# Memory layer of an eight-layer network: pair rotation by a VectorE shuffle instead of a second projection

**Profile.** One profiled execution on the slowest core, in us unless ns is written; L12 is line 12 of the kernel. 1 busy time (PEld: TensorE's weight loads), 2 busy tenths in 40 slices (PEclk: granted clock), 3 DMA queues, 4 the chain that ended last, 5 costly groups with the idle time before them and its releaser, 6 DMA issues. The chain is left out here.

```text
span 3213.4 us, 83029 instructions
## 1 busy us (share of the span) xinstructions
PE 2555.3 (80%) x32464; PEld 1928.5 (60%) x32464; DVE 1777.8 (55%) x5798; ACT 1403.7 (44%) x3433; POOL 932.3 (29%) x936
## 2 busy tenths in 40 slices
PE   2359976779943899999999978578888989889776
PEld 1149863558831334444444447568888888888776
DVE  3553336643344655665555523367787777787532
ACT  1236552255531445453444536344444444444354
POOL 0015650026640000000000005434554544554345
PEclk9659997669975878897878868888999998998778
DMA  3001120001145111110101001200000000000012
GB/s 108 0 32 41 44 84 3 27 20 43 42 126 170 26 27 31 26 41 16 50 17 31 2 27 36 90 3 3 3 3 3 3 3 3 3 4 3 28 30 83
DMA packets 61331, 107.37 MB, mean 33 GB/s; under 512 B 14420, under 2 KB 33533, under 8 KB 58526
## 3 DMA queue, kind: packets, MB, share of 16 engines
q1 hardware_dynamic: 47134, 73.82, 7.7%
q0 software_dynamic: 13824, 28.34, 3.2%
HBM read 70.74 MB, written 35.18 MB: 33 GB/s over the span
## 5 line engine op out<-in xcount | busy, mean ns | idle before, releaser
L1211 ACT ACTIVATE ca_pt<-ca_ps 128x512 f32<-128x512 f32 (+3 forms) x768 | 353.5, 491 | 438.2 <-PE ca_ps L1298 287.9
L568 PE MATMUL ffn_ps<-ffn_xst,ffn_up_w 128*128 128x128 f32 x3456 | 430.9, 279 | 0.9 <-issue 0.9
L568 PEld LDWEIGHTS ffn_ps<-ffn_xst,ffn_up_w 128*128 128x128 f32 x3456 | 412.6, 196 | 2.0 <-issue 2.0
L409 POOL MEMSET ffn_later<- 128x128 f32 x4 | 0.8, 205 | 1249.1 <-POOLq L42 1249.1
L1410 DVE TENSOR_REDUCE ca_m_far<-ca_ps 128x1 f32<-128x128 f32 (+5 forms) x384 | 238.8, 622 | 170.4 <-PE ca_ps L1274 166.7
L682 DVE TENSOR_TENSOR ffn_hid<-ffn_sg,ffn_ps 128x512 f32<-128x512 f32 x216 | 148.6, 688 | 324.0 <-PE ffn_ps L568 266.3
L1651 ACT ACTIVATE im_pe_<-im_s,im_nm 128x32 f32<-128x32 f32 x512 | 158.1, 310 | 316.5 <-DVE im_nm L1809 316.5
L1274 PE MATMUL ca_ps<-ca_stacks 72*128 72x512 bf16 (+3 forms) x768 | 239.2, 380 | 57.9 <-DMA ca_stacks<-scratch_piece 36.9
L1609 POOL TENSOR_TENSOR im_rope_qk<-im_t 128x512 f32<-128x512 f32 x128 | 202.5, 1582 | 284.9 <-DVE im_t L1790 284.9
L440 POOL DMA_INDIRECT ffn_xs<-ffn_x,ffn_token_at x216 | 208.9, 967 | 254.1 <-DVE ffn_token_at L665 189.5
L445 POOL DMA_INDIRECT ffn_y<-ffn_ys,ffn_result_at x216 | 210.4, 974 | 217.7 <-DVE ffn_ys L688 185.2
(11 more groups left out here) (316 smaller groups left out, 5230.9 us busy)
## 6 DMA issues: line engine op xcount, KB each, us to landing
ca_stacks<-scratch_piece SPq DMA_DIRECT2D x96, 192.0 KB
ffn_got<-ffn_y SPq DMA_DIRECT2D x48, 256.0 KB, 5.7
ffn_x<-ffn_xn SPq DMA_DIRECT2D x32, 256.0 KB, 2.0
scratch_piece<-ca_piece SPq DMA_DIRECT2D x24, 256.0 KB, 2.9
w_w<-in_L_ffn_experts_w_dram SPq DMA_DIRECT2D x2, 2048.0 KB, 12.2
scratch_toeplitz<-scratch_bias SPq DMA_DIRECT2D x2, 2048.0 KB, 14.4
ffn_xs<-ffn_x,ffn_token_at POOLq DMA_INDIRECT x216
ffn_y<-ffn_ys,ffn_result_at POOLq DMA_INDIRECT x216
```

Source lines behind the costliest of these rows:

```text
L568: last = nc.tensor.matmul(ps[:, bank, j * P:j * P + P], up_w[:, n % WS, first + j * P:first + j * P + P], xst[:, n % 2, :], start=True, st ...
L1211: nc.scalar.activation(pt[:, i % 8, lo - c0:hi - c0], ps[:, tile_bank(i), lo - c0:hi - c0], ACT.Exp, scale=SCALE).then_inc(p_ready, 1)
```

**Timings so far.**

- median of 3 runs: 3214.54 us (3195.63 to 3217.96)
- profiled execution, its own time: 3215.93 us
- span of the profile: 3213.4 us
- granted TensorE clock, whole span: 0.843
- steps of the memory layer: 2112 to 3008 us of the span
- granted clock in four quarters of them: 0.92, 0.93, 0.92, 0.91
- ScalarE features, exponential and relu (L1643, L1644): 597 and 592 ns each, x128
- ScalarE copy of lifted values and turned keys (L1637): 583 ns, x128
- VectorE 512-column passes (L1786, L1790, L1791, L1796): 689, 684, 682 and 690 ns each, x128
- GpSimd sum of the rotation (L1609): 1582 ns, x128

**Computes.**

```python
def rope(t, pos):
    ...
    t2 = t.reshape(t.shape[:-1] + (d // 2, 2))
    rot = jnp.stack((-t2[..., 1], t2[..., 0]), axis=-1).reshape(t.shape)
    return t * cos + rot * sin
...
qkv = xn @ w_qkv
...
def step(carry, inp):
    mem, z = carry
    q_s, k_s, v_s, qn_s, kn_s = inp
    scores = jnp.einsum('bhnd,bhmd->bhnm', q_s, k_s) * SCALE
    scores = jnp.where(mask, scores, -jnp.inf)
    sdpa = jnp.einsum('bhnm,bhmd->bhnd', jax.nn.softmax(scores, axis=-1), v_s)
    sq = elu1(qn_s)
    num = jnp.einsum('bhnk,bhkv->bhnv', sq, mem)
    den = jnp.einsum('bhnk,bhk->bhn', sq, z)[..., None]
    mem_out = num / (den + 1e-06)
    out = beta * mem_out + (1.0 - beta) * sdpa
    sk = elu1(kn_s)
    prev_v = jnp.einsum('bhnk,bhkv->bhnv', sk, mem) / jnp.einsum('bhnk,bhk->bhn', sk, z)[..., None]
    mem = mem + jnp.einsum('bhnk,bhnv->bhkv', sk, v_s - prev_v)
    z = z + sk.sum(axis=2)
    return ((mem, z), out)
```

**Modification.** q and k are projected once, with the weights in their own order, into one bank (`b_qk`). VectorE swaps neighbouring partitions with a shuffle inside groups of 32 (`mates`), GpSimd multiplies that by the sine table, and the table is laid out for neighbouring pairs. VectorE's order in an iteration becomes memory sum, features, shuffle, cosine product. ScalarE copies the transposed softmax into the four diagonal blocks of a tile that GpSimd zeroed once. The softmax product moves to the bank that became free, and its waits move with it.

```diff
-        b_a, b_s, UP = ps[:, 2, :], ps[:, 3, :], 4
-        b_lift, b_out, b_pv = ps[:, UP, :], ps[:, UP + 1, 0:P], ps[:, UP + 3, 0:QH * D]
+        UP = 4
+        b_qk = ps[:, 2, :]
+        b_lift, b_out, b_pv = ps[:, UP, :], ps[:, UP + 1, 0:P], ps[:, 3, 0:QH * D]
...
             @block.sync
             def _(sp):
-                for i, m in enumerate((wq, wq_sw, wk, wk_sw)):
-                    sp.dma_start(w4[:, i], m.rearrange("d (n f) -> d n f", f=P)).then_inc(S["loaded"], 16)
+                for i, m in enumerate((wq, wk)):
+                    sp.dma_start(w2[:, i], m.rearrange("d (n f) -> d n f", f=P)).then_inc(S["loaded"], 16)
...
             @block.gpsimd
-                nc.gpsimd.memset(own[:], 0.0).then_inc(S["made"], 1)
-                for b in range(BATCH):
-                    pool.wait_ge(S["made"], 9 + b)
-                    nc.gpsimd.memset(own[SEG * b:SEG * b + SEG, b, :], 1.0).then_inc(S["made"], 1)
-                pool.wait_ge(S["made"], 13)
+                nc.gpsimd.memset(pt_e[:], 0.0).then_inc(S["made"], 1)
...
                 def project(k):
                     if k >= 2:
                         pool.wait_ge(S["recalled"], k - 1)
+                    pool.wait_ge(S["mates_ready"], k + 1)
+                    seg = lambda ap: ap.rearrange("p (n t) -> p n t", t=SEG)
+                    nc.gpsimd.tensor_tensor(seg(t2[:]), seg(mates[:]), bc(cs[:, 1, :], 4 * P // SEG), ALU.mult).then_inc(S["t2_ready"], 1)
                     pool.wait_ge(S["ab_used"], k + 1)
+                    pool.wait_ge(S["t2_ready"], k + 1)
                     nc.gpsimd.tensor_tensor(rope_qk[:, k % 2].rearrange("p a b -> p (a b)"), t1[:], t2[:], ALU.add).then_inc(S["rope_ready"], 1)
 
-                def recall(j):
-                    pool.wait_ge(S["pt_ready"], j + 1)
-                    if j >= 2:
-                        pool.wait_ge(S["pv_ready"], j - 1)
-                    shape = [P, QH, BATCH, SEG]
-                    nc.gpsimd.tensor_tensor(pt_e[:, j % 2], pt[:, j % 2].unsqueeze(2).to_broadcast(shape), own[:].unsqueeze(1).to_broadcast(shape), ALU.mult).then_inc(S["pte_ready"], 1)
-
-                walk(lift=lift, project=project, recall=recall)
+                walk(lift=lift, project=project)
...
             @block.scalar
+                def learn(j):
+
+                    act.wait_ge(S["pt_ready"], j + 1)
+                    if j >= 2:
+                        act.wait_ge(S["pv_ready"], j - 1)
+                    for b in range(BATCH):
+                        rows = slice(SEG * b, SEG * b + SEG)
+                        last = nc.scalar.activation(pt_e[rows, j % 2, :, b, :], pt[rows, j % 2], ACT.Copy)
+                    last.then_inc(S["pte_ready"], 1)
...
-                walk(lift=lift_out, project=project, recall=recall, turn=turn)
+                walk(lift=lift_out, project=project, learn=learn, recall=recall, turn=turn)
...
             @block.tensor
                     for i in range(2):
                         for n in range(PB):
                             c = (i * PB + n) * P
-                            nc.tensor.matmul(b_a[:, c:c + P], w4[:, 2 * i, q * PB + n, :], x, start=True, stop=True)
-                            last = nc.tensor.matmul(b_s[:, c:c + P], w4[:, 2 * i + 1, q * PB + n, :], x, start=True, stop=True)
+                            last = nc.tensor.matmul(b_qk[:, c:c + P], w2[:, i, q * PB + n, :], x, start=True, stop=True)
...
                     pe.wait_ge(S["lifted"], min(k + 1, N + 1))
                     if j:
                         pe.wait_ge(S["mem_ready"], j)
-                        pe.wait_ge(S["m2_ready"], j)
...
                 def weigh(j):
                     pe.wait_ge(S["pte_ready"], j + 1)
-                    pe.wait_ge(S["mem_ready"], j + 1)
+                    if j:
+                        pe.wait_ge(S["m2_ready"], j)
...
             @block.vector
                 def project(k):
                     seg = lambda ap: ap.rearrange("p (n t) -> p n t", t=SEG)
                     tab = lambda i: bc(cs[:, i, :], 4 * P // SEG)
-                    dve.wait_ge(S["proj_ready"], k + 1)
-                    if k:
-                        dve.wait_ge(S["rope_ready"], k)
-                    nc.vector.tensor_tensor(seg(t2[:]), seg(b_s), tab(1), ALU.mult)
                     if k >= 2:
                         remember(k - 2)
                     dve.wait_ge(S["er_ready"], k + 1)
-                    nc.vector.tensor_tensor(seg(t1[:]), seg(b_a), tab(0), ALU.mult).then_inc(S["ab_used"], 1)
                     nc.vector.scalar_tensor_tensor(el[:, k % 2].rearrange("p a b -> p (a b)"), ee[:], 1.0, rr[:], ALU.min, ALU.add).then_inc(S["el_ready"], 1)
+                    if k:
+                        dve.wait_ge(S["rope_ready"], k)
+                    nc.vector.stream_shuffle(mates[:], b_qk, [i ^ 1 for i in range(32)]).then_inc(S["mates_ready"], 1)
+                    nc.vector.tensor_tensor(seg(t1[:]), seg(b_qk), tab(0), ALU.mult).then_inc(S["ab_used"], 1)
```

More of the change, by code:

```diff
@@ L1460, in causal_layer, with memory_layer @@
         s.clear()
-def memory_layer(nc, g, wq, wq_sw, wk, wk_sw, wv, w_out, ln_g, ln_b, mem_beta, rope):
+def memory_layer(nc, g, wq, wk, wv, w_out, ln_g, ln_b, mem_beta, rope):
     H, D, SEG = 16, 64, 32
@@ L1478, in memory_layer @@
         norm = Norm(nc, g, s)
-        w4 = s.sb("w4", [P, 4, H // 2, P])
+        w2 = s.sb("w2", [P, 2, H // 2, P])
         wv_s = s.sb("wv", [P, H * D])
@@ L1488, in memory_layer @@
         ee, rr = s.sb("ee", [P, 4 * P]), s.sb("rr", [P, 4 * P])
+        mates = s.sb("mates", [P, 4 * P])
         t1, t2 = s.sb("t1", [P, 4 * P]), s.sb("t2", [P, 4 * P])
@@ L1498, in memory_layer @@
         pt_e = s.sb("pt_e", [P, 2, QH, BATCH, SEG])
-        own = s.sb("own", [P, BATCH, SEG])
         nm, sm, rs = s.sb("nm", [P, QH]), s.sb("sm", [P, 2, QH]), s.sb("rs", [P, 2, QH])
@@ L1511, in memory_layer @@
         names = ("loaded", "made", "g_ready", "setup", "xn_ready", "turned", "xt_ready", "proj_ready", "lift_ready", "lifted",
-                 "er_ready", "ab_used", "el_ready", "rope_ready", "recalled", "rd_ready", "u1_ready", "u_ready", "s1_ready", "nm_ready",
+                 "er_ready", "mates_ready", "t2_ready", "ab_used", "el_ready", "rope_ready", "recalled", "rd_ready", "u1_ready", "u_ready", "s1_ready", "nm_ready",
                  "den_ready", "dn_ready", "p_ready", "pt_ready", "m1_ready", "sums_gated", "rsum_ready", "pv_ready", "upd_ready", "m2_ready",
@@ L1624, in _ @@
                 norm.act_std(act)
-                act.wait_ge(S["loaded"], 160)
+                act.wait_ge(S["loaded"], 128)
                 nc.scalar.activation(gate[:, 1, :], gate[:, 0, :], ACT.Exp, scale=-1.0)
@@ L1630, in _ @@
                     act.wait_ge(S["turned"], c + 1)
-                    nc.scalar.activation(XT[:, h * 16:h * 16 + 16, b * SEG:b * SEG + SEG], b_a.rearrange("p (w t) -> p w t", t=SEG), ACT.Identity,
+                    nc.scalar.activation(XT[:, h * 16:h * 16 + 16, b * SEG:b * SEG + SEG], b_qk.rearrange("p (w t) -> p w t", t=SEG), ACT.Identity,
                                          scale=lncol[:, 0:1], bias=lncol[:, 1:2]).then_inc(S["xt_ready"], 1)
@@ L1642, in project @@
                         act.wait_ge(S["el_ready"], k)
-                    nc.scalar.activation(ee[:], b_a, ACT.Exp)
-                    nc.scalar.activation(rr[:], b_a, ACT.Relu).then_inc(S["er_ready"], 1)
+                    nc.scalar.activation(ee[:], b_qk, ACT.Exp)
+                    nc.scalar.activation(rr[:], b_qk, ACT.Relu).then_inc(S["er_ready"], 1)
+                def learn(j):
[6 more added lines that the diff above has]
+                    last.then_inc(S["pte_ready"], 1)
                 def recall(j):
@@ L1753, in add @@
                     last.then_inc(S["out_ready"], 1)
-                pe.wait_ge(S["loaded"], 160)
-                pe.wait_ge(S["made"], 13)
+                pe.wait_ge(S["loaded"], 128)
+                pe.wait_ge(S["made"], 9)
                 for c in range(2 * BATCH):
@@ L1761, in _ @@
                     for n in range(CT):
-                        last = nc.tensor.transpose(b_a[:, n * P:n * P + P], norm.xn[:, n, :], g.ident[:])
+                        last = nc.tensor.transpose(b_qk[:, n * P:n * P + P], norm.xn[:, n, :], g.ident[:])
                     last.then_inc(S["turned"], 1)
@@ L1770, in _ @@
                 dve.wait_ge(S["g_ready"], 1)
-                dve.wait_ge(S["made"], 13)
+                dve.wait_ge(S["made"], 9)
                 nc.vector.tensor_scalar_add(gate[:, 1:3, :], gate[:, 1:3, :], 1.0).then_inc(S["setup"], 1)
@@ L1921, in build @@
             lambda: l1_experts("ffn2"),
-            lambda: memory_layer(nc, g, a["wq_halves"], a["wq_swapped"], a["wk_halves"], a["wk_swapped"], a["wv"], *(a["L1_attn_b_" + n] for n in ("w_out", "ln_g", "ln_b", "mem_beta")), a["rope_b"]),
```

(10 more changed lines are left out.)

**Predicted.** It took VectorE's chain behind the memory sum to bound plain steps, with the gain in low-clock stretches. 3214.5 + 16 (copies) - 48 (low clock) - 3 (weight loading) gave about 3180 us, between 3095 and 3255.

**After the run.** The edit hardly moved the run time (+0.48%).

| | before | after |
|---|---|---|
| median of 30 runs each, on the same chips | 3205.02 us | 3221.21 us |
| ratio | | 1.0048, interval 1.003 to 1.0065 |
| span of the profile | 3213.4 us | 3208.0 us |
| steps of the memory layer, first projection of q and k to the last | 895.3 us | 913.2 us |
| TensorE matmul busy in the steps | 796.9 us | 709.6 us |

The changed kernel is slower by 0.5%, 16 us by the medians. In the two profiled executions the steps alone are 18 us longer (895.3 to 913.2 us). The spans go the other way only because the profiled execution before reached the first step 22 us later (2108.8 against 2087.2 us), 20 us of it in the layers ahead, that the change does not touch, and 1.4 us in the set-up of the memory layer (from the issue of its first weight transfer to its first value matmul 31.16 us before and 29.72 us after).

What follows compares the result with a forecast made beforehand.

Steps and rivals of the forecast that it cites:

- What holds the step: Plain step at the full clock: all three 512-column VectorE passes stand behind the memory sum; 5.6 us a step.
- The loss at the full clock: Steps with the output projection: about 0.5 us more over every four steps, 16 us lost.
- The loss from ScalarE's copies: Softmax product waits for ScalarE's copies in steps with the output projection: 32 x 0.5 = 16 us lost.
- The gain at the low clock: Low-clock stretches of the memory layer: halved projection saves 1 to 1.5 us each, 37 to 55 us in all.
- 37 stretches: Low-clock stretches in the memory layer, from four steps averaging 28 us against about 24.3 at the full clock.
- The loading of the weights: Memory layer's weight loading gets shorter: 3 us gained.
- The way to the other side: TensorE gets the lower clock more often, longer VectorE chain stays: 0.5 us more every step, 3278 us; slower by over 1% 0.24.

**Why the prediction was wrong.**

It forecast 3180 us from a time before of 3214.54 us, so 1.1% faster; the changed kernel took 3221.21 us against 3205.02 in 30 runs of each, 0.5% slower. The memory layer makes 128 steps. Of every four, two are plain, one turns the outputs of a segment, and one projects and adds them. What follows on parts of a step is read from one trace of each kernel.

**What holds the step: right, and the main cause of the outcome.** The prediction said that VectorE's three 512-column passes (features, rotation operand, cosine product) would all stand behind the memory sum, and that this would use up what the earlier update gives. The slower time is the balance of these two. In a plain step at the full clock the memory update started 0.58 us earlier after the scores (2.54 us against 3.12), and from the memory sum to the next scores it took 0.81 us more (2.62 us against 1.81). In the kernel before, moving the sine product behind the memory sum and nothing else cost 2.3%, about 72 us. In the changed kernel, making the update wait again for VectorE's reading of the softmax product cost 1.7%, about 53 us. Each of these two prices holds more than the pass or the wait alone, since in each run a VectorE product of two SBUF tiles ran beside GpSimd and was longer for it, on the chain: it made about 0.2 us of the 0.9 us by which a plain step grew in the first, and 0.4 us of the 1.0 us by which the update came later in the second. With the shuffle left out the changed kernel was 1.8% faster, and the plain step shorter by 0.61 us, about the shuffle's time from start to start (0.62 us). So neither the projections nor ScalarE's copies hold the plain step, but the chain exponentials, lifted values, update, memory sum, features, shuffle, cosine product, scores, and the change puts somewhat more into it than it takes out.

**The loss at the full clock: half the size, and in other steps.** The prediction gave 16 us, all of it in the steps that project the outputs. Those became 0.06 us shorter. The loss was 0.98 us in four steps, 31 us over the layer: 0.24 us in each plain step (5.53 to 5.77; the prediction had 5.6) and 0.56 us in the step that turns the outputs (5.93 to 6.49), which alone is 18 us. There ScalarE copies the outputs ahead of the lifted values, so the update cannot start earlier, and the third pass behind the memory sum comes on top. The prediction did not look at this step. In the plain steps it lacked a collision of VectorE and GpSimd, 0.18 us in each or 11 us in all. A 128x4 product of two SBUF tiles took 498 ns in the mean instead of 163 and ended with GpSimd's rotation sum; GpSimd's next sum then ran under VectorE's features, which took 732 ns in the mean against 682. With the small product left out the plain step took 5.59 us and the program was 0.86% faster, 28 us, of which the steps at the full clock account for 15. The two VectorE instructions and GpSimd's sums read two SBUF tiles each; a reciprocal of one input took 170 ns under the same GpSimd sum. The Trainium skill, SBUF — State Buffer, "Who interferes with whom", says that a VectorE instruction with two SBUF inputs contends with a GpSimd instruction that reads SBUF, that the port pair they share is an exclusive lock, and that issue order decides who is blocked. The trace agrees: 0.61 us instead of 0.16, with both ends within 0.02 us.

**The loss from ScalarE's copies: none seen.** The prediction had the softmax product wait for ScalarE's copies in the steps with the output projection. With the widening back on GpSimd the ratio was 1.0034 against 1.0048, no measurable difference, and the step that adds the output took 7.66 us against 7.61.

**The gain at the low clock: the step that failed.** The prediction took 37 to 55 us off, 48 in its sum, because TensorE with half the projecting would lose less in each stretch at 1.2 GHz. The change did take 87 us of matmul busy time away (796.9 to 709.6 us), but outside the full clock only 13 us came back: the 31 us lost at the full clock less the 18 us that the steps grew. Two things were mis-sized. The first is the gain for a given amount of low clock. Before, the steps took about 110 us more than at the full clock throughout, with 147 us of low clock in them; after, about 97 us more, with 183 us of it. At the second rate the old 147 us would have cost 78 us, so the gain would have been about 32 us and not 48 (an estimate from these four numbers). The second is the amount, which the sum took as fixed: the 36 us more of low clock took back about 19 us of the 32. (The 37 stretches of the prediction are 35 by its own numbers; the trace before has 30 and the one after 36.)

With each projection made twice, so that TensorE had its old load again, there were 75 us of low clock, and the steps were 16 us shorter than in the changed kernel although they were 0.15 us longer each at the full clock; the program took 0.9997 of the time before. So the work taken from TensorE was worth nothing measurable in the end: what it cost in issue came back outside the full clock. The Trainium skill, TensorE: Matmul & The Clock Gate, Part 1, says that the throttled state is the default and that activity releases it. The run with the doubled matmuls agrees in the direction. Another does not: with the new order on VectorE alone TensorE had as much work in steps that were 58 us longer in all, and there were 124 us of low clock instead of 147, a difference that is within the scatter told next.

How sure the amounts are: the low-clock figures come from one trace of each kernel, and over a stretch of equal work they scattered between 211 and 261 us. The drop from 183 to 75 is larger than that; the rise from 147 to 183 is not. The granted clock of the whole span speaks for a rise as well: 0.854 in the mean of 26 executions before, 0.843 in 32 of the changed kernel, 0.858 in the 4 with the doubled matmuls. But the 16 executions of the changed kernel with the lower clock took as long as the 16 with the higher (medians 3221.2 and 3220.7 us), so what a microsecond of low clock costs in the time of the program stays open, and so does what brings it about.

**The loading of the weights.** The prediction took 3 us off for it; from the issue of the layer's first weight transfer to its first value matmul it was 31.16 us before and 29.72 us after. With this the sum nearly closes: 31 - 13 - 1 is 17 us, and 16 were measured.

**The way to the other side.** The prediction named a lower clock for a TensorE with less work as its strongest rival, at 3278 us. The direction is there, and the steps at the full clock did grow, but by 0.25 us in the mean and not by 0.5, and the low clock cost less for each microsecond of it than before (0.53 us against 0.75, from the figures above); the measured loss was 16 us, not 64. TensorE had over 1 us to spare in a plain step, which is the likely reason, not a shown one.

Open: whether the shuffle could stand ahead of the memory sum, where the sine product stood, was not tried. ScalarE reads the same PSUM bank for its features there (2471.89 to 2472.95 us in the step shown), and the kernel lets VectorE read it only after that.

**What to carry to other kernels.**

Before work is taken from one engine, follow the chain of a step through all engines: here 87 us of matmul busy time went and the kernel became no faster, because a pass of equal length moved from an idle stretch of VectorE to a place behind the memory sum. Follow it through each kind of step: the one that turns the outputs was one in four and lost more than the two plain ones together. Do not count the low clock of TensorE as a fixed number of microseconds when its load changes. And when a product moves to GpSimd, look in the timeline for VectorE instructions with two SBUF inputs that will start during it; a small one can take as long as GpSimd's whole remainder.

**What the runs showed of the hardware.**

- A VectorE product of 128x4 elements with both inputs in SBUF took 0.61 us beside a running GpSimd sum of 128x512 and ended within 0.02 us of it; alone it took 0.16 us. Features of 128x512 took 0.86 us instead of 0.68 beside a GpSimd sum of 128x256. A product of 128x256 took 0.74 us when the GpSimd sum had begun 0.8 us before it, and 0.43 us when it began first itself; then the GpSimd sum took 1.51 us instead of 1.27. Instructions with an input in PSUM, or with one input, kept their times.
- Twice as many projection matmuls, with the same results, brought the time at TensorE's low clock in the steps from 183 to 75 us and the mean granted clock there from 0.90 to 0.96; in the stretches at the full clock they cost 19 us (one trace of each kernel).
- The VectorE shuffle of 128x512 out of PSUM took 724 ns, against 689 ns for the product with a table that it replaced; from start to start it held VectorE for 0.62 us.
- Four ScalarE copies of 32x128, one to each group of 32 partitions, took 303 ns each in the mean and 1.25 us together, so they did not overlap.
